# A state-space scan kernel: three levels of accumulating DMA in the state sum, and TensorE's slots dealt anew

## The chip, the core and the metric

One core of a Trainium2 chip runs the whole program. Its engines are TensorE (PE), VectorE (DVE), ScalarE (ACT), GpSimd (POOL) and SyncE (SP), which works through DMA queues; each has its own instruction queue, runs it in order, and waits on semaphores for the others. The metric is the device time of the program in microseconds, from its first to its last instruction with what lies around it.

## What is computed

Two layers of a selective state-space block with residual, over one sequence of 4096 steps of 256 channels, then a layer norm and a mixture of experts. The change touches the state-space part:

```python
x = x + _block(_rmsnorm(x, norm_w[i]), ...)          # two layers
# in _block: in-projection, causal convolution of 4 taps, silu, x_proj to delta, B, C
dA = jnp.exp(delta[..., None] * -jnp.exp(a_log))     # 512 channels x 16 states
mi = ALPHA * delta[..., None] * Bm[:, :, None, :] * xb[..., None]
def scan_fn(carry, inp):
    v = BETA * v + mi_t
    h = dA_t * h + v
    y_t = jnp.einsum('ben,bn->be', h, C_t)           # the state sum
y = ys.transpose(1, 0, 2) + dp * xb                  # the skip term
y = y * jax.nn.silu(z)                               # the gate
return jnp.einsum('ble,de->bld', y, ow)              # the out-projection
```

All data is float32.

## The kernel before

The sequence is cut into 16 chunks of 256 steps per layer. In a chunk the 512 channels are 4 row blocks (`et`) of 128 partitions, and the 256 steps 4 blocks (`b`) of 64. A unit `u` is one pair, `et` outside and `b` inside: 16 units per chunk. `da[et]` holds, for each partition, 4 blocks x 16 states x 64 steps, first the decay factors, then the states, then the states times C.

What one unit passes through: ScalarE has written the decay factors (`exps(et, ...)`, line 504). TensorE writes the inputs of the recurrence to PSUM (`v_unit`, line 702, two matmuls of 512 columns, the halves of `pv[u % 2]`). VectorE adds the carried state (line 872) and scans both halves (line 878), then takes the end state (line 883, or 886 for the last block). GpSimd multiplies the states by C (`times_c`, line 964) and issues an accumulating DMA (line 969) that adds states 8 to 15 onto states 0 to 7 of that block. When the four blocks of an `et` have landed, TensorE sums the 8 states left and the skip term in PSUM `pY` (`n_sum`, lines 716 and 719), VectorE multiplies by silu(z) (`gate(et)`, line 897), and when all four `et` are gated, `out_proj` follows, two chunks later in the program.

Two units of PSUM exist, so the matmuls of unit u wait for the scan of unit u-2.

What sets the order: each engine has a table `items` written by hand. For TensorE, VectorE and GpSimd an entry names a slot (0 to 15), a kind and a function. TensorE runs `v_unit(u)` and then the entries of slot u; VectorE and GpSimd run the entries of slot u before their own unit. The kind says whose chunk it works on: `own` this one, `front` the next, `pre` the one after, `back` the previous, `late` the one before that. ScalarE's table is a plain list. `JOBS` and the functions `job_...` number the uses of the two PSUM tiles `pp`, in the order in which TensorE fills them, so that waits can be counted.

The step size of the next chunk goes round four engines: TensorE's `x_proj` (slot 4) and `dt_proj` (slot 5), ScalarE's `softplus_in` (lines 469 to 475), GpSimd's `step_size` (line 956, slot 6), ScalarE's logarithm `softplus_ln` (line 480), VectorE's `step_size` (lines 825 and 828, slot 7) and `step_input` (line 839, slot 8). `u_block(b)` (lines 683 and 688) and ScalarE's `ut_copy(b)` (line 489) then make the left factors of the next chunk's `v_unit`, and `moving(b)` (line 851) the right ones, from `b_transpose` (line 668). Line 865 forms the first state of a row block.

`da[et]` of the next chunk may be written by ScalarE once `nsum_done` counts that `et`; `xc` once `skip_done` does. SyncE loads `cb` (C spread over the partitions, 512 KB per block) and the inputs.

Of the kernel before, what the change touches and what calls it, by code (L numbers as in the profile page):

```python
# [23 lines left out]
ALU = mybir.AluOpType  # L24
# [9 lines left out]
N = 16  # L34
# [18 lines left out]
SPLIT = (0, 3, 6, N // 2)  # L53
# [46 lines left out]
def job_x(g, k, i):  # L100

    return JOBS * g + i + (1 if k == 0 else -1)
# [17 lines left out]
def job_u(g, k, b):  # L120

    return JOBS * g + b + (8 if k in (0, NC - 1) else 9)
# [7 lines left out]
def build_mamba(nc, ins, seq):  # L130

    with ExitStack() as ctx:
# [6 lines left out]
        def sem(name):  # L139
# [63 lines left out]
            "halo_set", "padded", "rest_copied", "skip_set", "waited_sp", "waited_pe", "waited_pool",  # L203
            "skip_done")}
        cb_loaded = [sem(f"cb_loaded{b}") for b in range(NB)]
        halves_added = [sem(f"halves_added{b}") for b in range(NB)]
# [141 lines left out]
        def _(act):  # L348
# [173 lines left out]
            def conv_in(g, c, cc):  # L522
                for f in (x_norm, xnT_scale, halo_front, xb_copy(0), xb_copy(1), halo_keep, conv_out(0),
                          conv_out(1)):
                    f(g, c, cc)

            def front(g, c, cc):
                conv_in(g, c, cc)
                for f in (xc_silu, exp_ln, dbc_copy, softplus_in, softplus_ln):
                    f(g, c, cc)  # L530
                for b in range(NB):
# [5 lines left out]
            items = [("own", exps(2, 0, 8)),  # L537
# [15 lines left out]
                     ("front", ut_copy(0)),  # L553
                     ("front", exps(0, 4, 8)),
                     ("front", ut_copy(1)),
                     ("front", exps(0, 8, 12)),
                     ("front", ut_copy(2)),
                     ("front", exps(0, 12, N)),
                     ("front", ut_copy(3)),
                     ("front", exps(1, 0, 4)),  # L560
                     ("pre", halo_front),
                     ("pre", xb_copy(0)),
                     ("pre", xb_copy(1)),
                     ("pre", halo_keep),
                     ("front", exps(1, 4, 8)),
                     ("pre", conv_out(0)),
                     ("front", exps(1, 8, N)),
                     ("pre", conv_out(1))]
# [15 lines left out]
        def _(pe):  # L584
# [40 lines left out]
            def conv(i):  # L625
                def f(g, c, cc):
                    slot = ring(job_conv(g, c, i), job_conv(0, c, i))
                    pe.wait_ge(s["halo_done"], g + 1)
                    pe.wait_ge(s["proj_read"], job_x(g, c, i) + 1)
                    for e in range(2):  # L630
                        et = 2 * i + e
                        for k in range(TAPS):
                            mm = pe.matmul(pp[slot][:, e, :], wdiag[:, et, k, :], xb[:, et, k:k + TC],  # L633
                                           start=(k == 0), stop=(k == TAPS - 1))
                    mm.then_inc(s["proj_done"], 1)
                return f
# [69 lines left out]
            def n_sum(et, part):  # L706


                def f(g, c, cc):
                    if part == 0:  # L710
                        if c or et:
                            pe.wait_ge(s["gate_done"], ET * g + et)
                        for b in range(NB):
                            pe.wait_ge(halves_added[b], 16 * (ET * g + et + 1))
                        take_waits(pe, s["waited_pe"])
                        pe.matmul(pY[:, 0:TC], skip[:, et, :], xc[c % 2][:, et, :], start=True, stop=False
                                  ).then_inc(s["skip_done"], 1)
                    for n in range(SPLIT[part], SPLIT[part + 1]):
# [835 lines left out]
```

## Time and profile before

| | us |
|---|---|
| median of 3 runs | 3228.54 |
| lowest and highest | 3228.17, 3234.21 |
| the profiled execution | 3228.59 |
| its span, first to last instruction | 3226.8 |
| TensorE busy in the span | 2696.2 |
| VectorE busy | 2128.3 |
| GpSimd busy | 1934.1 |
| ScalarE busy | 1633.0 |

The scan of both layers fills the span to about 2710 us; the experts follow. A line of the timeline gives the start, the duration, the engine, the line of the kernel and the operation, for several instructions in a row with their count, and in brackets the idle time of the engine before and what ended it. One float32 matmul leaves two records. A DMA record on GpSimd is the issue, not the transfer.

### The profile page before, as it was taken

Reading aid. Unit: us, or ns where it says so; the run is one execution under the profiler, and the core shown is the slowest. Engines: PE = TensorE matmul, PEld = TensorE weight load, DVE = VectorE, ACT = ScalarE, POOL = GpSimd, SP = SyncE. Lnnn points to the kernel's source line nnn. Section 1 sums busy time; section 2 is a strip of 40 time slices with the busy share of each in tenths; the row PEclk is TensorE's granted clock in tenths of the full one; section 3 lists DMA queues with packets and bytes.
Section 4 is the critical chain, followed back from the end, with each engine's and each line's share of the span. In section 5 each row is a group of like instructions: output and inputs, shape, how many; then the busy total and the mean of one; then the engine's idle time right before and its main releaser. Section 6 shows DMA issues by size and latency. Waiting matters only on the chain. (4 is left out here: it accounts for less than half of the span.)

```text
span 3226.8 us, 36010 instructions
## 1 busy us (share of the span) xinstructions
PE 2696.2 (84%) x9828; PEld 1729.3 (54%) x9828; DVE 2128.3 (66%) x3013; ACT 1633.0 (51%) x3709; POOL 1934.1 (60%) x1197
## 2 busy tenths in 40 slices
PE   2899999999999998758999999999999985417993
PEld 1455555555555555435555555555555543414662
DVE  1677777777777778617777777777777784581113
ACT  4665566555666556156656555566666540102221
POOL 0477667667666677607766676676776773004662
PEclk9999999999999999979999999999999997557997
DMA  6244444444444444314444444444444444502544
GB/s 189 40 89 91 89 91 93 91 89 94 91 93 92 90 85 95 70 61 85 87 91 89 90 90 88 90 90 91 88 91 88 87 93 111 168 1 66 104 97 124
DMA packets 164356, 293.82 MB, mean 91 GB/s; under 512 B 18480, under 2 KB 76848, under 8 KB 163824
## 3 DMA queue, kind: packets, MB, share of 16 engines
q0 software_dynamic: 86096, 154.71, 27.6%
q1 hardware_dynamic: 74000, 133.55, 13.1%
q10 hardware_dynamic: 4128, 4.19, 0.4%
q14 instruction: 97, 0.79, 0.1%
q8 instruction: 35, 0.57, 0.1%
HBM read 132.48 MB, written 34.08 MB: 52 GB/s over the span
## 5 line engine op out<-in xcount | busy, mean ns | idle before, releaser
L964 POOL TENSOR_TENSOR da<-da,cb 128x1024 f32<-128x1024 f32 x512 | 1297.3, 2534 | 460.7 <-DVE first L883 252.2
L878 DVE TENSOR_TENSOR_SCAN da<-da,pv 128x512 f32<-128x512 f32 x1024 | 1193.9, 1208 | 17.7
L702 PE MATMUL pv<-mv,ut 128*128 128x512 f32 x2048 | 1036.5, 628 | 155.6 <-DVE da L878 155.5
L504 ACT ACTIVATE da<-dl,rate 128x256 f32<-128x256 f32 x2048 | 853.9, 496 | 89.3 <-PE pY L719 83.8
L702 PEld LDWEIGHTS pv<-mv,ut 128*128 128x128 f32 x2048 | 380.6, 196 | 574.7 <-DVE da L878 298.9
L969 POOL DMA_DIRECT2D da<-da x512 | 448.9, 877 | 333.2 <-POOL da L964 314.6
L719 PE MATMUL pY<-da,ident 128*128 128x256 f32 x2048 | 510.6, 383 | 0.0
L719 PEld LDWEIGHTS pY<-da,ident 128*128 128x128 f32 x2048 | 394.0, 192 | 161.7 <-issue 119.6
L872 DVE TENSOR_TENSOR pv<-pv,first 128x16 f32<-128x16 f32 x512 | 91.3, 178 | 445.9 <-PE pv L702 430.1
L489 ACT ACTIVATE ut<-pp 80x512 f32<-80x512 f32 (+1 forms) x128 | 76.0, 594 | 390.6 <-PE pp L688 389.2
L612 PE MATMUL pp<-xnT,w_in 128*128 128x256 f32 x1024 | 246.0, 390 | 3.7 <-ACT xnT L403 3.7
L612 PEld LDWEIGHTS pp<-xnT,w_in 128*128 128x128 f32 x1024 | 200.5, 196 | 60.7 <-issue 29.2
L633 PE MATMUL pp<-tmp,wdiag 128*128 128x256 f32 x1024 | 231.0, 378 | 0.0
L851 DVE TENSOR_TENSOR mv<-tri,pD 64x1024 f32<-64x1024 f32 x128 | 153.9, 1206 | 84.6 <-PE pD L668 84.6
L633 PEld LDWEIGHTS pp<-tmp,wdiag 128*128 128x128 f32 x1024 | 193.7, 189 | 27.5
L865 DVE TENSOR_TENSOR first<-a,hlast 128x16 f32<-128x16 f32 x128 | 152.4, 1191 | 15.9 <-ACT da L511 15.1
L436 ACT ACTIVATE tmp<-pp,prm 128x256 f32<-128x256 f32 x128 | 53.8, 471 | 194.9 <-PE pp L633 194.9
L825 DVE SCALAR_TENSOR_TENSOR tmp<-tmp 128x1024 f32<-128x1024 f32 x32 | 76.3, 2386 | 113.4 <-ACT tmp L480 113.4
L1478 POOL DMA_INDIRECT xa<-x_table,token_e x8 | 7.8, 977 | 225.8 <-DVE token_e L1411 223.7
L956 POOL TENSOR_TENSOR dl<-dl,tmp 128x1024 f32<-128x1024 f32 x32 | 84.6, 2644 | 93.2 <-ACT tmp L473 93.2
L688 PE MATMUL pp<-ut,mv 128*16 128x512 f32 x252 | 139.2, 635 | 1.2 <-ACT ut L489 0.9
L1472 POOL DMA_INDIRECT x_total<-xb,token_e x64 | 100.2, 1565 | 57.3 <-DVE xb L1429 24.6
(153 smaller groups left out, 2616.8 us busy)
## 6 DMA issues: line engine op xcount, KB each, us to landing
da<-da POOLq DMA_DIRECT2D x512, 256.0 KB, 3.3
cb<-c_rows SPq DMA_DIRECT2D x128, 512.0 KB, 4.1
x_in<-seq SPq DMA_DIRECT2D x32, 256.0 KB, 2.7
xo<-seq SPq DMA_DIRECT2D x32, 256.0 KB, 3.1
seq<-xo SPq DMA_DIRECT2D x32, 256.0 KB, 2.2
w<-in_w SPq DMA_DIRECT2D x16, 512.0 KB, 6.1
da<-in_x ACTq DMA_DIRECT2D x2, 2048.0 KB, 21.9
xa<-in_x SPq DMA_DIRECT2D x4, 1024.0 KB, 5.7
```

What stands on the lines that cost most here:

```text
L504: ins_ = act.activation(da[et][:, :, n, :], dl[q][:, et, :].rearrange("p (b t) -> p b t", b=NB), ACT.Exp, scale=rate[:, et, n:n + 1])
L612: mm = pe.matmul(pp[slot][:, e, :], w_in[:, k, m:m + P], xnT[q][:, k, :], start=(k == 0), stop=(k == DK - 1))
L633: mm = pe.matmul(pp[slot][:, e, :], wdiag[:, et, k, :], xb[:, et, k:k + TC], start=(k == 0), stop=(k == TAPS - 1))
L688: mm = pe.matmul(flat[slot][BT:BT + N, :], mv[from_q][from_b][:, :, BT - 1], ut[from_q][from_b][:], start=True, stop=True)
L702: mm = pe.matmul(pv[u % 2][:, h * HN:(h + 1) * HN, :], ut[q][b][:, et * P:(et + 1) * P], mv[q][b][:, h * HN:(h + 1) * HN, :], start=True, ...
L719: mm = pe.matmul(pY[:, 0:TC], ident[:], da[et][:, :, n, :], start=False, stop=(n == SPLIT[3] - 1))
L851: dve.tensor_tensor(mv[q][b][0:BT, :, :], tri[:].rearrange("p (o t) -> p o t", o=1).broadcast_to([BT, N, BT]), bT.rearrange("p (n o) -> p ...
L865: dve.tensor_tensor(first[:, et, :], a0[et][:, 0, :], hlast[:, et, :], ALU.mult).then_inc(s["first_done"], 1)
L878: dve.tensor_tensor_scan(a[:, to], a[:, to], v[:, to], 0.0, ALU.mult, ALU.add).then_inc(s["scan_done"], 1)
L964: pool.tensor_tensor(h, h, cb[:, b, :], ALU.mult).then_inc(s["p_done"], 1)
L969: pool.dma_start(da[et][:, b, 0:N // 2, :], da[et][:, b, N // 2:N, :], accum_op=ALU.add).then_inc(halves_added[b], 16)
L1472: pool.indirect_dma_start(total, bass.IndirectOffsetOnAxis(ap=token_e[q][:, g:g + 1], axis=0), oe[q][:, g, :], None, compute_op=ALU.add).t ...
```

## The change

- **Halves.** The accumulating DMA of line 969 now covers two blocks and is issued after units with odd `b` only.
- **Quarters and eighths.** Two new functions on GpSimd, `add_quarters(et)` and `add_eighths(et)`, add states 4 to 7 onto 0 to 3 and then 2 and 3 onto 0 and 1, for all four blocks of an `et` in one DMA each. Each waits for the landing of the level before.
- **TensorE.** `n_sum(et)` sums 2 states in place of 8, and is one entry in place of three. The skip term is a function of its own. The convolution is four entries in place of two.
- **The tables** of TensorE, VectorE, ScalarE and GpSimd are dealt anew; `step_size` moves from slot 6 to 7 on GpSimd and from 7 to 8 on VectorE, `dt_proj` from 5 to 6, and ScalarE's `softplus_ln` stands behind `exps(3, 0, 4)` and `exps(3, 0, 4)` behind `softplus_in`.

```diff
-SPLIT = (0, 3, 6, N // 2)
+LEFT = 2
...
-                     ("own", exps(3, 0, 4)),
                      ("front", softplus_in),
                      ("late", square),
+                     ("own", exps(3, 0, 4)),
+                     ("front", softplus_ln),
                      ("own", exps(3, 4, 8)),
-                     ("front", softplus_ln),
+                     ("pre", xnT_scale),
                      ("own", exps(3, 8, N)),
-                     ("pre", xnT_scale),
...
+            def skip_term(et):
+                def f(g, c, cc):
+                    if c or et:
+                        pe.wait_ge(s["gate_done"], ET * g + et)
+                    pe.matmul(pY[:, 0:TC], skip[:, et, :], xc[c % 2][:, et, :], start=True, stop=False
+                              ).then_inc(s["skip_done"], 1)
+                return f
+            def n_sum(et):
+                def f(g, c, cc):
+                    pe.wait_ge(s["eighths_added"], 16 * (ET * g + et + 1))
+                    for n in range(LEFT):
                         mm = pe.matmul(pY[:, 0:TC], ident[:], da[et][:, :, n, :], start=False,
-                                       stop=(n == SPLIT[3] - 1))
-                    if part == 2:
-                        mm.then_inc(s["nsum_done"], 1)
+                                       stop=(n == LEFT - 1))
+                    mm.then_inc(s["nsum_done"], 1)
...
-            items = [(0, "back", n_sum(2, 2)),
...
+            items = [(0, "front", conv(3)),
...
+                     (2, "back", n_sum(2)),
...
+                     (8, "back", n_sum(3)),
...
+                     (10, "own", n_sum(0)),
...
+                     (14, "own", n_sum(1)),
...
                 pool.tensor_tensor(h, h, cb[:, b, :], ALU.mult).then_inc(s["p_done"], 1)
+                if b % 2 == 0:
+                    return
+                h2 = b // 2
                 pool.wait_ge(s["p_done"], NU * g + u + 1)
                 if c or et:
-                    pool.wait_ge(halves_added[b], 16 * (ET * g + et))
+                    pool.wait_ge(halves_added[h2], 16 * (ET * g + et))
                 take_waits(pool, s["waited_pool"])
-                pool.dma_start(da[et][:, b, 0:N // 2, :], da[et][:, b, N // 2:N, :], accum_op=ALU.add
-                               ).then_inc(halves_added[b], 16)
-
-            items = [(6, "front", step_size)]
+                to = da[et][:, b - 1:b + 1, :, :]
+                pool.dma_start(to[:, :, 0:N // 2, :], to[:, :, N // 2:N, :], accum_op=ALU.add
+                               ).then_inc(halves_added[h2], 16)
+
+            def add_quarters(et):
+                def f(g, c, cc):
+                    for h2 in range(2):
+                        pool.wait_ge(halves_added[h2], 16 * (ET * g + et + 1))
+                    if c or et:
+                        pool.wait_ge(s["quarters_added"], 16 * (ET * g + et))
+                    take_waits(pool, s["waited_pool"])
+                    pool.dma_start(da[et][:, :, 0:N // 4, :], da[et][:, :, N // 4:N // 2, :], accum_op=ALU.add
+                                   ).then_inc(s["quarters_added"], 16)
+                return f
+            def add_eighths(et):
+                def f(g, c, cc):
+                    pool.wait_ge(s["quarters_added"], 16 * (ET * g + et + 1))
+                    if c or et:
+                        pool.wait_ge(s["eighths_added"], 16 * (ET * g + et))
+                    take_waits(pool, s["waited_pool"])
+                    pool.dma_start(da[et][:, :, 0:N // 8, :], da[et][:, :, N // 8:N // 4, :], accum_op=ALU.add
+                                   ).then_inc(s["eighths_added"], 16)
+                return f
+
+            items = [(2, "back", add_quarters(3)),
+                     (6, "own", add_quarters(0)),
+                     (7, "front", step_size),
+                     (10, "own", add_quarters(1)),
+                     (14, "own", add_quarters(2))]
+            items += [(3, "back", add_eighths(3)),
+                      (7, "own", add_eighths(0)),
+                      (11, "own", add_eighths(1)),
+                      (15, "own", add_eighths(2))]
```

The engine where most is added is GpSimd. In the rows of its queue a multiplication reads `TENSOR_TENSOR da<-da,cb`, `step_size` reads `dl<-dl,tmp`, and a DMA row gives partitions and elements. Before, slots 5 to 8, from the multiplication of unit 5:

```order
L964 TENSOR_TENSOR da1<-da1,cb 128x1024
L969 DMA da1<-da1 128x512
L955 REGISTER_ALU
L956 TENSOR_TENSOR dl0<-dl0,tmp1 128x1024
L961 REGISTER_ALU
L964 TENSOR_TENSOR da1<-da1,cb 128x1024
L969 DMA da1<-da1 128x512
L961 REGISTER_ALU
L964 TENSOR_TENSOR da1<-da1,cb 128x1024
L969 DMA da1<-da1 128x512
```

Every multiplication has its DMA, and `step_size` stands in slot 6. After, slots 5 to 7:

```order
L966 TENSOR_TENSOR da1<-da1,cb 128x1024
L972 ISA
L975 DMA da1<-da1 128x2x512
L987 DMA da0<-da0 128x4x256
L963 REGISTER_ALU
L966 TENSOR_TENSOR da1<-da1,cb 128x1024
L957 REGISTER_ALU
L958 TENSOR_TENSOR dl0<-dl0,tmp1 128x1024
L999 DMA da0<-da0 128x4x128
L963 REGISTER_ALU
L966 TENSOR_TENSOR da1<-da1,cb 128x1024
L975 DMA da1<-da1 128x2x512
```

Unit 6 has no DMA of its own now; the quarters of block 0 stand directly behind the halves of unit 5, and `step_size` has moved behind unit 6, with the eighths of block 0 behind it.

TensorE, slots 14 and 15 before (`pv` is the unit's matmuls, `pY` skip term and state sum, `pp<-tmp3,wdiag` the convolution):

```order
L716 MATMUL pY<-xc1,skip 128x256
L719 MATMUL pY<-da2,ident 128x256 x3
L633 MATMUL pp1<-tmp3,wdiag 128x256 x8
L701 REGISTER_ALU
L702 MATMUL pv1<-mv13,ut13 128x512
L701 REGISTER_ALU
L702 MATMUL pv1<-mv13,ut13 128x512
L719 MATMUL pY<-da2,ident 128x256 x3
L596 REGISTER_ALU
L633 MATMUL pp0<-tmp3,wdiag 128x256 x8
```

And after:

```order
L712 MATMUL pY<-xc0,skip 128x256
L720 REGISTER_ALU
L722 MATMUL pY<-da1,ident 128x256 x2
L630 REGISTER_ALU
L632 MATMUL pp1<-tmp3,wdiag 128x256 x4
L701 REGISTER_ALU
L702 MATMUL pv1<-mv03,ut03 128x512
L701 REGISTER_ALU
L702 MATMUL pv1<-mv03,ut03 128x512
L632 MATMUL pp1<-tmp3,wdiag 128x256 x4
L594 REGISTER_ALU
L632 MATMUL pp0<-tmp3,wdiag 128x256 x4
```

Slot 14 sums block 1 where it summed part of block 2, with 2 matmuls in all; the convolution stands in pieces of four, and its last piece has moved on to slot 0 of the next chunk.

## Rows read from the trace of the kernel before

**Rows 1.** The page: span, busy time of each engine, TensorE clock in 40 slices
```profile
span 3226.8 us, 36010 instructions
...
PE 2696.2 (84%) x9828; PEld 1729.3 (54%) x9828; DVE 2128.3 (66%) x3013; ACT 1633.0 (51%) x3709; POOL 1934.1 (60%) x1197
...
PEclk9999999999999999979999999999999997557997
```

**Rows 2.** Busy time (instructions) of each engine in one period, clock, DMA share, GB/s
```profile
989.40:1068.60 79.20, 73.60 (x266) 46.69 (x266) 60.36 (x80) 47.45 (x109) 55.29 (x34) 0.98 0.43 90
```

**Rows 3.** Timeline of GpSimd: start us, us, operation; the multiplication's group last
```profile
1002.34 2.67 POOL L956 TENSOR_TENSOR dl<-dl,tmp 128x1024 f32<-128x1024 f32 x1
...
1030.74 2.50 POOL L964 TENSOR_TENSOR da<-da,cb 128x1024 f32<-128x1024 f32 x1
...
1033.85 0.88 POOL L969 DMA_DIRECT2D da<-da  x1 [0.62 <-POOL da L964]
...
1034.46 2.66 POOL L964 TENSOR_TENSOR da<-da,cb 128x1024 f32<-128x1024 f32 x1
...
L964 POOL TENSOR_TENSOR da<-da,cb 128x1024 f32<-128x1024 f32 x17 | 42.6, 2505 | 14.7 <-DVE hlast L886 8.1 <-DVE first L883 6.4
```

**Rows 4.** Timeline of TensorE, slots 5, 10 and 11
```profile
995.45 1.89 PE L658 MATMUL pp<-dbc,w_dt 96*128 96x256 f32 x8
...
1017.57 2.24 PE L702 MATMUL pv<-mv,ut 128*128 128x512 f32 x4 [1.25 <-DVE da L878]
...
1025.24 1.46 PE L719 MATMUL pY<-da,ident 128*128 128x256 f32 x6
...
1026.53 0.60 PE L683 MATMUL pp<-ident,tmp 128*64 128x128 f32 x4
...
1028.04 1.98 PE L702 MATMUL pv<-mv,ut 128*128 128x512 f32 x4
```

**Rows 5.** Timeline of VectorE, step sizes of two chunks, units 7 and 8
```profile
927.02 2.45 DVE L825 SCALAR_TENSOR_TENSOR tmp<-tmp 128x1024 f32<-128x1024 f32 x1 [1.07 <-ACT tmp L480]
...
1001.16 1.21 DVE L851 TENSOR_TENSOR mv<-tri,pD 64x1024 f32<-64x1024 f32 x1 [2.74 <-PE pD L668]
...
1006.12 2.45 DVE L825 SCALAR_TENSOR_TENSOR tmp<-tmp 128x1024 f32<-128x1024 f32 x1 [1.07 <-ACT tmp L480]
...
1009.75 0.18 DVE L872 TENSOR_TENSOR pv<-pv,first 128x16 f32<-128x16 f32 x1
...
1012.50 1.23 DVE L839 SCALAR_TENSOR_TENSOR tmp<-dl,xc 128x1024 f32<-128x1024 f32 x1
...
1013.64 2.32 DVE L865 TENSOR_TENSOR first<-a,hlast 128x16 f32<-128x16 f32 x1
...
1016.08 0.18 DVE L872 TENSOR_TENSOR pv<-pv,first 128x16 f32<-128x16 f32 x1
```

**Rows 6.** GpSimd's issues: line 950 (64 rows), line 969 (min/median/max ns), line 1472
```profile
38.68 0.73 POOL L950 DMA_DIRECT2D seq<-in_x  x1 [34.15 <-DMA x_in<-seq]
...
L969 POOL DMA_DIRECT2D da<-da x289: 876/876/902, 900.5 to 2398.8; - x145
...
3169.18 1.56 POOL L1472 DMA_INDIRECT x_total<-xb,token_e  x1 [0.31 <-issue]
```

**Rows 7.** DMA over 4 us with one accumulation: slices; packets, MB, share; landing us
```profile
DMA  0000000000000000399999999989993100000000
...
q0 software_dynamic: 144, 0.26, 38.1%
...
da<-da POOLq DMA_DIRECT2D x1, 256.0 KB, 3.3
```

**Rows 8.** The same over 4 us, one accumulation of 1 KB rows into DRAM
```profile
q0 software_dynamic: 144, 0.13, 29.0%
```

**Rows 9.** DMA issues from 1034 to 1046 us, beside the loads of cb
```profile
da<-da POOLq DMA_DIRECT2D x4, 256.0 KB, 5.0
```

**Rows 10.** Timeline of VectorE at the end of layer 0
```profile
1362.35 0.42 DVE L897 TENSOR_TENSOR y<-pY,sz 128x256 f32<-128x256 f32 x1 [11.75 <-PE pY L719]
```

More of the change, by code:

```diff
@@ L623, in x_part, with conv @@
                 return f
-            def conv(i):
+            def conv(et):
                 def f(g, c, cc):
[L627 to L635, printed above, removed]
+                    i, e = divmod(et, 2)
+                    slot = job_conv(0, c, i) % 2
+                    if e == 0:
+                        ring(job_conv(g, c, i), 2 + slot)
+                        pe.wait_ge(s["halo_done"], g + 1)
+                        pe.wait_ge(s["proj_read"], job_x(g, c, i) + 1)
+                    for k in range(TAPS):
+                        mm = pe.matmul(pp[slot][:, e, :], wdiag[:, et, k, :], xb[:, et, k:k + TC],
+                                       start=(k == 0), stop=(k == TAPS - 1))
+                    if e == 1:
+                        mm.then_inc(s["proj_done"], 1)
                 return f
@@ L743, in front @@
             def front(g, c, cc):
-                for f in (x_transpose, x_part(0), x_part(1), conv(0), conv(1), x_proj, dt_proj, b_transpose):
+                for f in (x_transpose, x_part(0), x_part(1), conv(0), conv(1), conv(2), conv(3), x_proj, dt_proj,
+                          b_transpose):
                     f(g, c, cc)
@@ new lines, in _ @@
+            items = [(0, "front", conv(3)),
+                     (2, "back", skip_term(2)),
+                     (2, "back", n_sum(2)),
+                     (2, "own", z_part(0)),
+                     (3, "back", skip_term(3)),
+                     (3, "own", z_part(1)),
+                     (4, "late", out_proj(0)),
+                     (5, "late", out_proj(1)),
+                     (5, "front", x_proj),
+                     (6, "front", dt_proj),
+                     (8, "back", n_sum(3)),
+                     (7, "front", b_transpose),
+                     (8, "pre", x_transpose),
+                     (10, "own", skip_term(0)),
+                     (10, "own", n_sum(0)),
+                     (10, "front", u_block(0)),
+                     (10, "pre", x_part(0)),
+                     (11, "front", u_block(1)),
+                     (12, "front", u_block(2)),
+                     (12, "pre", x_part(1)),
+                     (13, "front", u_block(3)),
+                     (14, "own", skip_term(1)),
+                     (14, "own", n_sum(1)),
@@ L979, in main, with post @@
                     times_c(g, c, u)
-            layers(pool, lambda l: None, step_size, main, lambda g, c, cc: None)
+            def post(g, c, cc):
+                add_quarters(3)(g, c, cc)
+                add_eighths(3)(g, c, cc)
+            layers(pool, lambda l: None, step_size, main, post)
 def build_experts(nc, ins, x0, x2, out):
```

99 lines of the change are left out of this document (32 added, 67 removed).

## The prediction

> **What bounds the kernel now.** The page first: TensorE is busy 84% of the span, VectorE 66%, GpSimd 60%, and its clock row stands at 9 tenths wherever the scan runs [rows 1]. Both layers repeat one chunk of 256 steps; one period runs from one step-size instruction of VectorE (line 825) to the next, 927.02 to 1006.12, which is 79.1 us [rows 5]. In such a period TensorE is busy 73.6 us, VectorE 60.4, GpSimd 55.3 at a granted clock of 0.98 [rows 2]. So the question is which ring of waits closes a period, and the timelines give it. I call A(u) the moment when VectorE starts unit u (line 872), and P(u) that when TensorE starts its matmuls for it. P(u) needs the first half of the scan of unit u-2, some 1.4 us after A(u-2). From P(10) at 1017.57 TensorE hardly waits until the next chunk's b_transpose; then VectorE takes over with moving(0), unit 6, step_size, unit 7, step_input and the start of unit 8, and frees P(10) again 1.5 us after A(8) [rows 4, 5]. TensorE's part is some 63 us, VectorE's 16.
>
> **What the change takes from TensorE.** A matmul over 256 columns costs 0.43 us (three in 1.29) [rows 4]. Per chunk 4 x 6 = 24 go, 10.3 us; the rest is dealt to other slots. From P(10) to the end of dt_proj in slot 6 there then stand 13 units of 2 x 0.86, 3 sums of 2 x 0.43, 4 skip terms of 0.43, 4 u_blocks of 1.51 and 12 groups of four matmuls (x_part, z_part, conv, out_proj, x_proj, dt_proj): 22.4 + 2.6 + 1.7 + 6.0 + 20.8 = 53.5 us, and 1.5 more, since the same count for the kernel before gives 61.3 where the timeline has 62.8 (1017.57 to the end of b_transpose, one period after 1001.2) [rows 4, 5]. From the end of dt_proj (995.45 and 1.73) to line 825 ScalarE's softplus, GpSimd's step_size and the logarithm take 8.9 us, line 825 and 828 take 3.6, the first state of row block 2 (line 865) 1.3, and P(10) follows 1.5 after A(8) [rows 4, 5]. This **TensorE ring** is 70.4 us, 8.7 less than today. VectorE's work does not change (60.4). If nothing else closed later, the gain would be 30 periods x 8.7 = 261 us.
>
> **What it adds to GpSimd.** Issues stay 16 per chunk: 8 of two blocks (256 rows of 2 KB), 4 of quarters (512 rows of 1 KB), 4 of eighths (512 of 512 B), where there were 16 of 128 rows. Two things are not in the trace: the issue of so many rows, and their transfer.
> Issue: 64 rows took 0.73 us, 128 rows 0.88 [rows 6]. The line through both gives 0.0023 us a row: 1.17 us for 256 and 1.77 for 512. From below it costs what it costs now, 0.88; from above it grows in proportion, 1.75 and 3.51. I take the line, since the two rows are the only pair that differ in count; that one is DRAM to DRAM is its weakness.
> Transfer: one DMA of 128 rows of 2 KB kept the engines busy 1.5 us of its 3.3 to landing (38.1% of 4 us x 16, 0.19 us per row on its engine) [rows 7]; beyond issue and transfer 0.9 us are left. Half-size rows cost at least half, 0.095; the nearest measured ones, 1 KB rows added into DRAM, 29.0% of 4 us x 16 for 128 rows, 0.145 at most, 0.13 counting all 144 packets [rows 8]. 32 rows per engine are then 3.0 to 4.1 us. I take 3.3, nearer the lower, for rows inside SBUF. Halves of two blocks take 3.1.
> A DMA issue on GpSimd stops its multiplications. The queue runs in order: what stands behind quarters and eighths are the multiplications, behind these the next step_size, for which ScalarE's logarithm and VectorE wait.
>
> **The GpSimd ring, which I expect to decide.** add_quarters(0) stands right behind the halves of unit 5, and likewise after units 9, 13 and 1, so its transfer queues behind 3.1 us of halves. It lands 1.17 + 0.9 + 3.1 + 3.3 = 8.5 us after their issue began, 7.0 after its own (which starts 1.17 + 0.3 later). add_eighths comes one multiplication later, and waits for that landing at the head of the queue: 7.0 - (1.77 - 0.27 + 2.51) = 3.0 us. Step by step from A(8):
> - until the multiplication of unit 9 can start: two units of 2.7 and step_input of 1.2 on VectorE, 6.65 [rows 5];
> - 14 multiplications (units 9 to 15, 0 to 6) of 2.51: 35.1 [rows 3];
> - 7 issues of halves, 0.62 for the multiplication's end and 1.17, of which 0.27 overlaps the next multiplication in the 3 that no quarters follow (1034.46 starts before 1033.85 + 0.88 ends): 11.7 [rows 3];
> - 4 issues of quarters, 0.31 between two issues [rows 6] and 1.77 - 0.27: 7.2;
> - 3 issues of eighths (slots 11, 15, 3), each 3.0 of waiting and 1.5: 13.5;
> - step_size 2.67, logarithm 1.1, line 825 and 828 3.6, line 865 1.3: 8.7 [rows 3, 5].
> Sum 82.9 us against 79.1. GpSimd does not come to this today: 3.72 us per unit is under TensorE's pace [rows 3]. The stretch would be GpSimd's from unit 9 to step_size, with TensorE and VectorE idling. The sums of block 2 (slot 2) come late too, but hide under it: TensorE has 12 us to spare in this ring.
> At the end of each layer nothing covers the levels: VectorE waits 11.75 us for the last sum today [rows 10]. Halves, quarters and eighths one after the other, 5.2 + 6.0 + 4.4, and two matmuls replace 3.3 and nine: 8 us more, 16 for two layers.
> **Sum:** profiled execution 3228.6 us (median 3228.5), of it 30 periods closed by this ring: + 30 x 3.8 + 16 = 3358 us. Skip terms of their own, the split convolutions, xb_copy between ut_copies: no cost here, since they lie on engines with 8 us and more of slack; without that slack their order is the TensorE ring's above.
> Transfers beside the loads of cb land after 5.0 us rather than 3.3 [rows 9]; that falls on slots 14 and 15 and would add up to 1.7 a period. I leave it for the range.
>
> **A rule beside the rows.** GpSimd's issues of 128 rows last 876 to 902 ns in 289 cases, and the one of 64 rows 729 [rows 6]; so the count matters, and I keep the line. The Trainium skill (DMA: Bandwidth & Descriptors, anatomy of one DMA) calls descriptor generation small and says that many descriptors can be emitted before the incremental cost shows. By the rule, with my transfer time, an issue would stay at 0.88 and a period at 77.4 us, 3194 in all; the two rows speak against it as far as they go, and it is rival 1 with a cheaper transfer.
>
> **Rivals.**
> 1. Cheap issues, faster: 256 and 512 rows cost 0.88 like 128, and 1 KB rows half of 2 KB. Halves 9.7, quarters 3.7, eighths 3 x (3.6 + 0.6) = 12.6: 76.5 us, hence 3228.6 - 78 + 16 = 3167. For it: an issue may be mostly fixed cost, as 0.73 at 64 rows says. Against: both bounds must be met at once.
> 2. GpSimd keeps up, and the eighths have landed when their turn comes: the TensorE ring decides, 70.4 us, 3228.6 - 261 + 12 = 2980. For it: TensorE is the fullest engine now. Against: it needs waits of nothing where I find 3 us three times a period.
> 3. Slower by much: issue in proportion to rows, 4.1 us transfers: 15.8 + 14.2 + 18.0 in place of 32.4 make 98 us, 3830. It decides as soon as an issue of 512 rows is over 2.5 us. Against: 64 to 128 rows added 0.15, not 0.4.
> 4. The ring closes at 79: within 0.2% of today. It needs issues of about 1.0 and 1.2 us.
>
> **How the numbers follow.** Forecast's case (period 80 to 88, 3255 to 3510) 0.50; rival 1: 0.22; rival 2: 0.13; rival 3: 0.08; rival 4: 0.07. A measurement of this kernel tells some 0.2% from no change. Faster 0.34 (rivals 1 and 2 less what of them ends near today), same 0.07, slower 0.59. The range 3150 to 3540 takes in rivals 1 and 4 and the unknown costs, and leaves out rivals 2 and most of 3.
>
> **What would show it.** Right: GpSimd's accumulating DMAs of 512 rows last near 1.8 us; idle time before add_eighths released by the quarters' DMA, some 3 us, three times a chunk; VectorE waiting for the logarithm several us before line 825, TensorE busy under 80% of a period. Wrong: issues that stay at 0.9 us, no idle time before them, and a multiplication that waits for VectorE's hlast or first as today; then TensorE is still the engine that the others wait for. A granted clock that falls under 0.9 in the scan, with TensorE less busy, would be a cost that I count at nothing, since it is 9 tenths in slices with TensorE at 8 [rows 1].

## The result, and the profile after

| | before | after |
|---|---|---|
| median, us | 3228.36 (4 runs) | 3443.57 (4 runs) |
| lowest and highest | 3227.74, 3234.21 | 3441.50, 3448.69 |
| ratio, 95% interval | | 1.0665, 1.0646 to 1.0683 |
| the profiled execution | 3228.59 | 3448.69 |
| period, step_size to step_size on GpSimd | 79.1 | 84.7 (83.0 to 86.6) |
| from the last step_size of layer 0 to the first of layer 1 | 174.0 | 206.0 |

The changed kernel is 6.7% slower: 215 us, where 130 were forecast. The page of the changed kernel, with the lines that answer to [rows 1], and the accumulating queue:

```profile
span 3446.9 us, 32854 instructions
...
PE 2482.3 (72%) x8292; PEld 1499.8 (44%) x8292; DVE 2545.0 (74%) x3013; ACT 1637.7 (48%) x3709; POOL 2121.7 (62%) x1197
...
PEclk8989988899898988869888889998988886556997
...
q0 software_dynamic: 217168, 255.37, 48.5%
```

TensorE lost 214 us of work and is the fullest engine no more; VectorE, with the same instructions, gained 417 us of busy time. No engine is over 74%, so this is a ring of waits and not a full engine. The page's costliest groups of the changed kernel (count, then busy us and mean ns, then idle time before and who ended it) say where:

```profile
L966 POOL TENSOR_TENSOR da<-da,cb 128x1024 f32<-128x1024 f32 x512 | 1456.6, 2920 | 130.2 <-DVE first L885 127.0
...
L999 POOL DMA_DIRECT2D da<-da x128 | 164.5, 1285 | 518.9 <-DMA da<-da 506.2
L975 POOL DMA_DIRECT2D da<-da x256 | 306.9, 1199 | 168.1 <-POOL da L966 162.1
L885 DVE TENSOR_TENSOR first<-a,da 128x16 f32<-128x16 f32 x384 | 350.6, 913 | 13.1
...
L888 DVE COPY hlast<-da 128x16 f32<-128x16 f32 x128 | 298.6, 2333 | 4.4
```

GpSimd waits 506 us at line 999, the head of add_eighths, for the quarters' landing (3.95 us each of 128). Its multiplications, which in [rows 3] waited for VectorE's `first` and `hlast` 14.5 us in a period, now wait for VectorE 127 us in the whole span: GpSimd is behind VectorE. Here is the ring on GpSimd's timeline of the changed kernel, from the step_size of one chunk to that of the next:

```profile
1068.42 3.33 POOL L958 TENSOR_TENSOR dl<-dl,tmp 128x1024 f32<-128x1024 f32 x1
...
1085.02 2.36 POOL L966 TENSOR_TENSOR da<-da,cb 128x1024 f32<-128x1024 f32 x1 [0.55 <-DVE first L885]
1088.04 1.20 POOL L975 DMA_DIRECT2D da<-da  x1 [0.66 <-POOL da L966]
1088.79 1.77 POOL L987 DMA_DIRECT2D da<-da  x1
1089.78 3.16 POOL L966 TENSOR_TENSOR da<-da,cb 128x1024 f32<-128x1024 f32 x1
1096.85 1.27 POOL L999 DMA_DIRECT2D da<-da  x1 [3.90 <-DMA da<-da]
1097.66 2.85 POOL L966 TENSOR_TENSOR da<-da,cb 128x1024 f32<-128x1024 f32 x1
...
1117.81 1.30 POOL L999 DMA_DIRECT2D da<-da  x1 [5.05 <-DMA da<-da]
...
1129.91 1.28 POOL L987 DMA_DIRECT2D da<-da  x1
...
1137.45 1.28 POOL L999 DMA_DIRECT2D da<-da  x1 [3.88 <-DMA da<-da]
...
1149.98 3.21 POOL L966 TENSOR_TENSOR da<-da,cb 128x1024 f32<-128x1024 f32 x1
1152.29 3.20 POOL L958 TENSOR_TENSOR dl<-dl,tmp 128x1024 f32<-128x1024 f32 x1
```

Read it from 1085.02 (unit 9): halves, quarters behind them, one multiplication, then 3.90 us of nothing until the quarters have landed; the same at 1117.81 and 1137.45. From 1085.02 to 1152.29 GpSimd waits for no other engine, only for its own multiplications and DMAs. The windows of the changed kernel: the whole period (compare [rows 2]), TensorE's first 6.9 us after its long idle stretch, and the 63.6 us that follow, almost to the end of the period:

```profile
1068.42:1152.29 83.87, 65.31 (x217) 39.18 (x216) 76.77 (x81) 47.60 (x109) 61.26 (x35) 0.90 0.70 126
1079.77:1086.62 6.85, 6.85 (x17) 3.34 (x17) 6.21 (x9) 1.25 (x4) 5.08 (x3) 0.67 0.45 77
1086.62:1150.22 63.60, 56.35 (x197) 35.24 (x196) 58.12 (x65) 39.17 (x90) 46.09 (x28) 0.97 0.71 129
```

VectorE in the same place, its timeline, from unit 7 to A(8) in the words of the prediction:

```profile
1067.31 4.47 DVE L888 COPY hlast<-da 128x16 f32<-128x16 f32 x1
...
1072.86 1.23 DVE L827 SCALAR_TENSOR_TENSOR tmp<-tmp 128x1024 f32<-128x1024 f32 x1 [0.75 <-ACT tmp L480]
...
1075.27 2.88 DVE L867 TENSOR_TENSOR first<-a,hlast 128x16 f32<-128x16 f32 x1
1078.27 0.18 DVE L874 TENSOR_TENSOR pv<-pv,first 128x16 f32<-128x16 f32 x1
```

A copy of 16 elements per partition lasts 4.47 us here; the mean over the span is 2333 ns, where it was 230. And TensorE's timeline at P(10):

```profile
1079.77 3.78 PE L702 MATMUL pv<-mv,ut 128*128 128x512 f32 x4 [11.31 <-DVE da L880]
```

The wait for the scan, 1.25 us before the matmuls of unit 10 [rows 4], has grown to 11.31.

### The profile page after: what moved, and what is told of

It reads as the page before. It is cut to its first block and busy times, and to the rows that moved or that the text cites. A ratio compares the mean times of both kernels' runs of the same rounds, so it can differ in the third digit from the quotient of the medians.

```text
span 3446.9 us, 32854 instructions
## 1 busy us (share of the span) xinstructions
PE 2482.3 (72%) x8292; PEld 1499.8 (44%) x8292; DVE 2545.0 (74%) x3013; ACT 1637.7 (48%) x3709; POOL 2121.7 (62%) x1197
## 3 DMA queue, kind: packets, MB, share of 16 engines
q0 software_dynamic: 217168, 255.37, 48.5%
## 5 line engine op out<-in xcount | busy, mean ns | idle before, releaser
L966 POOL TENSOR_TENSOR da<-da,cb 128x1024 f32<-128x1024 f32 x512 | 1456.6, 2920 | 130.2 <-DVE first L885 127.0
L702 PE MATMUL pv<-mv,ut 128*128 128x512 f32 x2048 | 1074.0, 649 | 420.3 <-DVE da L880 420.1
L999 POOL DMA_DIRECT2D da<-da x128 | 164.5, 1285 | 518.9 <-DMA da<-da 506.2
L975 POOL DMA_DIRECT2D da<-da x256 | 306.9, 1199 | 168.1 <-POOL da L966 162.1
L885 DVE TENSOR_TENSOR first<-a,da 128x16 f32<-128x16 f32 x384 | 350.6, 913 | 13.1
L722 PE MATMUL pY<-da,ident 128*128 128x256 f32 x512 | 171.2, 466 | 221.7 <-DMA da<-da 221.7
L888 DVE COPY hlast<-da 128x16 f32<-128x16 f32 x128 | 298.6, 2333 | 4.4
L610 PE MATMUL pp<-xnT,w_in 128*128 128x256 f32 x1024 | 288.3, 432 | 3.7 <-ACT xnT L403 3.7
L722 PEld LDWEIGHTS pY<-da,ident 128*128 128x128 f32 x512 | 115.7, 235 | 270.7 <-DMA da<-da 239.1
L899 DVE TENSOR_TENSOR y<-pY,sz 128x256 f32<-128x256 f32 x128 | 53.7, 420 | 238.5 <-PE pY L722 238.4
L987 POOL DMA_DIRECT2D da<-da x128 | 222.0, 1734 | 8.8 <-DMA da<-da 8.7
L1472 DVE TENSOR_SCALAR xb<-pY,gate_e 128x256 f32<-128x256 f32 x56 | 24.5, 479 | 155.9 <-PE pY L1308 155.9
```

The lines of the kernel that those rows point to most:

```text
L610: mm = pe.matmul(pp[slot][:, e, :], w_in[:, k, m:m + P], xnT[q][:, k, :], start=(k == 0), stop=(k == DK - 1))
L702: mm = pe.matmul(pv[u % 2][:, h * HN:(h + 1) * HN, :], ut[q][b][:, et * P:(et + 1) * P], mv[q][b][:, h * HN:(h + 1) * HN, :], start=True, ...
L885: dve.tensor_tensor(first[:, et, :], a0[et][:, b + 1, :], h_end, ALU.mult).then_inc(s["h_done"], 1)
L888: dve.tensor_copy(hlast[:, et, :], h_end).then_inc(s["h_done"], 1)
L966: pool.tensor_tensor(h, h, cb[:, b, :], ALU.mult).then_inc(s["p_done"], 1)
L975: pool.dma_start(to[:, :, 0:N // 2, :], to[:, :, N // 2:N, :], accum_op=ALU.add).then_inc(halves_added[h2], 16)
```

## The experiments

The theory, **G** in the expectations: GpSimd's queue decides, because add_eighths waits at its head for a transfer; move or drop that wait and the time goes below that of the kernel before. Its rivals: what decides is the amount of work that came in, of VectorE's stretched instructions or of issues and transfers (**W**), or TensorE's new slots are at fault (**S**). A later expectation calls **P** the theory that VectorE's waits for GpSimd inside its instructions stand in the ring of the two-level kernel. Every edit below is made to the changed kernel; ratios are to the kernel before, run on the same chip. Differences in us compare medians of different sets of runs, in all of which the kernel before has a median between 3228 and 3230 us.

**Two levels.** The eighths go, and TensorE sums four states.

```diff
-LEFT = 2
+LEFT = 4
...
-                    pe.wait_ge(s["eighths_added"], 16 * (ET * g + et + 1))
+                    pe.wait_ge(s["quarters_added"], 16 * (ET * g + et + 1))
...
-            items += [(3, "back", add_eighths(3)),
-                      (7, "own", add_eighths(0)),
-                      (11, "own", add_eighths(1)),
-                      (15, "own", add_eighths(2))]
```

> Edit: the third level goes; quarters are the last, TensorE sums 4 states per row block in place of 2, slots as in the changed kernel. Theory G (GpSimd's ring: add_eighths waits at the head of its queue for the quarters' landing): three waits of about 4.3 us and three issues of 1.3 leave the ring, 83.9 - 16 = 68 us, so TensorE's ring decides, 70.4 + 3 sums x 2 x 0.43 = 73 us a period, total about 3110 us, faster than both kernels. Theory W (it is the amount of work: transfers, port waits of VectorE beside GpSimd's multiplications): a quarter of the added DMA time goes, period 80 or more, 3330 or more. Theory S (TensorE's new slots are at fault): no change but for 8 more matmuls a chunk, 3440 or more.

3091.66 us, ratio 0.9574 (0.9559 to 0.9590): 4.3% faster than the kernel before. The period is 74.0 us. TensorE's timeline and a window behind it, two-level kernel:

```profile
1029.72 3.78 PE L702 MATMUL pv<-mv,ut 128*128 128x512 f32 x4 [7.39 <-DVE da L880]
```

```profile
1029.72:1037.22 7.50, 7.50 (x18) 4.50 (x19) 5.24 (x8) 1.03 (x4) 5.57 (x2) 0.60 0.16 27
1037.22:1089.00 51.78, 51.78 (x187) 32.83 (x187) 40.67 (x60) 32.93 (x76) 38.52 (x22) 1.00 0.72 136
```

In both windows TensorE's busy time equals the window: with GpSimd's wait gone it works without a gap for 59.3 of the 74.0 us, and the rest is the way of the step size round the other engines. So its ring closes the period, as rival 2 had it. What follows: the third level and its wait cost 352 us, and removing them costs TensorE only 2 more matmuls per sum.

**Late eighths.** The same three levels, each add_eighths one slot later.

```diff
-            items += [(3, "back", add_eighths(3)),
-                      (7, "own", add_eighths(0)),
-                      (11, "own", add_eighths(1)),
-                      (15, "own", add_eighths(2))]
+            items += [(4, "back", add_eighths(3)),
+                      (8, "own", add_eighths(0)),
+                      (12, "own", add_eighths(1)),
+                      (0, "back", add_eighths(2))]
```

> Edit: each add_eighths stands one slot later on GpSimd (4, 8, 12 and 0 of the next chunk in place of 3, 7, 11, 15), all work the same. Theory G: two multiplications and a halves issue now cover the quarters' landing, the waits of 4.3 us shrink to under 1, the ring falls to 71 to 74 us, total 3110 to 3170 us. Theory W: all transfers and issues are still there, so 3400 to 3450 us. Theory S: 3440 us. If the sums then wait for later eighths on TensorE, this shows as its wait for the DMA in slots 2 and 14.

3234.93 us (10 runs), ratio 1.0013 (0.9998 to 1.0028), period 78.6: 209 us back, but not the 3110 to 3170 expected. GpSimd's wait has gone (14.3 us in the span, from 506). Other engines now wait instead, as the timeline of this kernel shows for the sum in slot 14:

```profile
1051.78 2.07 PE L722 MATMUL pY<-da,ident 128*128 128x256 f32 x4 [4.19 <-DMA da<-da]
...
1053.99 0.42 DVE L899 TENSOR_TENSOR y<-pY,sz 128x256 f32<-128x256 f32 x1 [5.74 <-PE pY L722]
```

TensorE's sum comes before the eighths have landed, and VectorE's gate waits for the sum. These waits are not new. In the span TensorE waits 206 us for the eighths, and 222 in the changed kernel; VectorE waits 301 us for the sums, and 238 in the changed kernel. There they stood beside GpSimd's longer ring; here nothing longer covers them. I had moved the level and left its consumer where it was.

**Small adds.** Quarters and eighths of block 0 alone, 128 rows each; the sums of blocks 1 to 3 lack the states of these levels.

```diff
-                    pool.dma_start(da[et][:, :, 0:N // 4, :], da[et][:, :, N // 4:N // 2, :], accum_op=ALU.add
+                    pool.dma_start(da[et][:, 0:1, 0:N // 4, :], da[et][:, 0:1, N // 4:N // 2, :], accum_op=ALU.add
...
-                    pool.dma_start(da[et][:, :, 0:N // 8, :], da[et][:, :, N // 8:N // 4, :], accum_op=ALU.add
+                    pool.dma_start(da[et][:, 0:1, 0:N // 8, :], da[et][:, 0:1, N // 8:N // 4, :], accum_op=ALU.add
```

> Edit: add_quarters and add_eighths cover only the first of the four blocks (128 rows in place of 512), so the output of the other blocks leaves states out of the sum; issues, waits and order stay. Theory G: the quarters land 2.5 to 4 us earlier, issues last 0.9 in place of 1.3, so the waits at add_eighths are 1 us or less and the period is 71 to 74 us, 3110 to 3170. If instead the number of issues and their place count and not how long they take: over 3350. Theory S: 3440.

3170.96 us (one run), 1 us above the range expected; the period is 76.2 where 71 to 74 were expected. The count of instructions, waits and their order is that of the changed kernel; the landing of the quarters falls to 5.1 us (from 7.5) and the wait at line 999 from 506 to 230 us, 1.8 each time where I expected 1 or less. So the price goes with the landing time. That the quarters still take 5.1 us at a quarter of the size would fit the halves queued in front of them; late quarters, below, test that.

**One level.** Halves alone, TensorE sums eight states, with the new slots.

```diff
-LEFT = 2
+LEFT = 8
...
-            items = [(2, "back", add_quarters(3)),
-                     (6, "own", add_quarters(0)),
-                     (7, "front", step_size),
+            items = [(7, "front", step_size)]
...
```

> Edit: only the halves are left (two blocks per DMA), TensorE sums 8 states per row block in one piece, in the new slots. This is the change of tables alone with the old amount of TensorE work. Theory G: no wait at the head of GpSimd's queue is left, TensorE's ring decides with 6 more matmuls in each of 3 sums, 70.4 + 7.7 = 78 us, total 3200 to 3240 us, about the kernel before. Theory S: the new slots cost by themselves, 3350 or more.

3195.50 us, ratio 0.9902 (0.9885 to 0.9918), period 78.4; the range expected began at 3200. Halves of two blocks and the new slots are worth 1% by themselves; the loss is not theirs.

**Late sums.** Late eighths, and now the consumers one slot later as well.

```diff
-                     (2, "back", n_sum(2)),
...
-                     (3, "back", skip_term(3)),
+                     (3, "back", n_sum(2)),
...
+                     (4, "back", skip_term(3)),
...
-                     (14, "own", n_sum(1)),
+                     (15, "own", n_sum(1)),
...
-            items = [(2, "back", gate(2)),
+            items = [(3, "back", gate(2)),
...
-                      (14, "own", gate(1))]
+                      (15, "own", gate(1))]
```

> Edit: add_eighths one slot later on GpSimd as in e2_late_eighths, and now TensorE's sums of blocks 1 and 2 also one slot later (15 and 3 in place of 14 and 2), with their gates on VectorE and skip_term(3) (slot 4). Work the same. e2 came to 3235 us with GpSimd's waits gone, but with 5 to 8 us of waiting for the eighths on TensorE in slots 14 and 2 of a period. Theory G, extended (the three levels one after the other take longer than the slots leave; whoever stands in front of them waits): one slot is 3.4 to 4 us, so both waits shrink to about 1 us and the period comes to 74 to 75, total 3110 to 3150 us. Theory W (amount of transfers: DMA engines 74% busy): 3220 or more, with landings that stay late.

3093.36 us, ratio 0.9594 (0.9570 to 0.9619), period 73.6; it is 17 us below the range expected. The page of this kernel has the same packets and bytes on the accumulating queue as the changed kernel, and its timeline what is left of the waits, on GpSimd and on TensorE:

```profile
q0 software_dynamic: 217168, 255.37, 55.4%
```

```profile
1064.17 1.30 POOL L999 DMA_DIRECT2D da<-da  x1 [2.77 <-DMA da<-da]
...
1069.88 1.13 PE L722 MATMUL pY<-da,ident 128*128 128x256 f32 x4 [1.62 <-DMA da<-da]
```

Nothing was taken away: the same 217,168 packets, the same arithmetic, 350 us less. The order is the cause, and neither the amount of DMA traffic nor the number of issues. The waits that are left are longer than the 1 us expected. In the span TensorE waits 92 us for the eighths, and VectorE 148 us for the sums.

**Two levels, step_size first.** The two-level kernel with step_size in slot 6, ahead of unit 6's multiplication.

```diff
                      (6, "own", add_quarters(0)),
-                     (7, "front", step_size),
+                     (6, "front", step_size),
```

> Edit: e1_two_levels with GpSimd's step_size ahead of the multiplication of unit 6 in place of behind it. In e1 the ring is TensorE's, 74.7 us, and contains this: softplus is ready about 1.5 us before step_size starts, since a multiplication of 3.4 us stands ahead. Theory G with its second ring: step_size starts when ScalarE is ready, the ring is 1.5 to 2 us shorter, total 3030 to 3050 us. Against: GpSimd then idles until ScalarE is ready and its multiplications come later; if quarters or sums then wait, 3092 or more.

3086.17 us, ratio 0.9551 (0.9534 to 0.9568), the lowest ratio here, though 36 us above the range expected; the period stayed at 74. VectorE's timelines of the two-level kernel and of this one at the same place:

```profile
1020.45 2.80 DVE L888 COPY hlast<-da 128x16 f32<-128x16 f32 x1
...
1024.33 2.43 DVE L827 SCALAR_TENSOR_TENSOR tmp<-tmp 128x1024 f32<-128x1024 f32 x1 [0.75 <-ACT tmp L480]
```

```profile
1019.25 2.79 DVE L888 COPY hlast<-da 128x16 f32<-128x16 f32 x1
...
1022.29 3.26 DVE L827 SCALAR_TENSOR_TENSOR tmp<-tmp 128x1024 f32<-128x1024 f32 x1
```

The logarithm no longer keeps VectorE waiting (no bracket in the last row), but line 827 grew from 2.43 to 3.26 us, and from 2356 to 2999 ns in the mean: part of the wait became duration.

**Late quarters.** Late eighths, with quarters one slot later too, away from the halves.

```diff
-            items = [(2, "back", add_quarters(3)),
-                     (6, "own", add_quarters(0)),
+            items = [(3, "back", add_quarters(3)),
                      (7, "front", step_size),
-                     (10, "own", add_quarters(1)),
-                     (14, "own", add_quarters(2))]
+                     (7, "own", add_quarters(0)),
+                     (11, "own", add_quarters(1)),
+                     (15, "own", add_quarters(2))]
```

> Edit: e2_late_eighths with add_quarters one slot later too (3, 7, 11, 15), so that quarters do not stand behind a halves DMA issued 1.5 us before. This looks at the prediction's term for the queue: the quarters' landing, 7.5 to 7.9 us from issue in the changed kernel and e2, should fall to 1.3 + 0.9 + 3.3 = 5.5 us where the halves are out of the way. The eighths stand one slot behind the quarters and behind a multiplication, halves issue and multiplication, so GpSimd should not wait. Total about that of e2, 3200 to 3280 us, since the levels together end no earlier than there. If the landing stays at 7.5, it is the rows' own transfer and not the queue.

3305.88 us (one run), period 80.5. It is slower than with late eighths alone, and 26 us above the range expected. The chain's end moved later: TensorE waits 263 us in the span for the eighths, from 206, and GpSimd 107 us at line 999, where I expected no wait. Its use is the landing of the quarters; the first line is of the changed kernel, the second of this one (least, median and most over 128 transfers):

```profile
DMA to landing us min/median/max: 5.4/7.5/10.9
```

```profile
DMA to landing us min/median/max: 5.4/5.7/10.2
```

Directly behind halves the quarters land 1.8 us later, in the median, than with a multiplication between.

**Three levels and two levels, hlast by a reduction.** VectorE's stretched copy of the end state in a form with one input and no copy mode, on the changed kernel and on the kernel with step_size first.

```diff
-                    dve.tensor_copy(hlast[:, et, :], h_end).then_inc(s["h_done"], 1)
+                    dve.tensor_reduce(hlast[:, et, :], da[et][:, b, :, BT - 1:BT], AXX, ALU.add
+                                      ).then_inc(s["h_done"], 1)
```

> Edit: the changed kernel, but VectorE's copy of the last state (hlast, 128x16) is a tensor_reduce over one element. In the changed kernel this copy lasts 2.3 us in the mean, up to 4.5, against 0.18 alone: it waits while GpSimd multiplies. Theory G: GpSimd's ring decides, VectorE's copy is late beside it, so the total moves by under 1% (3410 to 3450 us). Theory W (VectorE's waits for GpSimd are what makes the change slow): 4 copies x 2.1 us x 32 chunks = 270 us are to be had, 3200 to 3300 us. If the new instruction waits as the copy did, nothing moves and its duration shows it.

> Edit: e6_two_levels_step_first with the same tensor_reduce in place of the copy. e6 took the logarithm off VectorE's path, and yet its period stayed at 74.1 us as e1's 74.0: the copy (2.79 us) and line 827 (3.26 against 1.23) then filled the time, both while GpSimd multiplied. Theory P (VectorE's instruction waits for GpSimd's stand in the ring now): the copy's 2.6 us go, of which line 827 gives some back as it still waits for the multiplication; period 72 to 73.5, total 3030 to 3075. Against: line 827 just waits until the same multiplication ends, 3080 to 3090.

3454.44 us, ratio 1.0701 (1.0683 to 1.0719), and 3086.17 us, ratio 0.9561 (0.9548 to 0.9574): no gain in either. The first is 4 us above the range of G and the second inside that of the case against P. Groups of the changed kernel with the reduction:

```profile
L867 DVE TENSOR_TENSOR first<-a,hlast 128x16 f32<-128x16 f32 x128 | 209.0, 1633 | 15.8 <-ACT da L511 8.9 <-DVE hlast L888 6.6
...
L827 DVE SCALAR_TENSOR_TENSOR tmp<-tmp 128x1024 f32<-128x1024 f32 x32 | 39.2, 1225 | 228.9 <-ACT tmp L480 228.9
```

The reduction itself takes 180 ns in the mean, where the copy took 2333. The time saved reappears: line 867 lasts 1633 ns in place of 573, and the wait for the logarithm is 228.9 us in place of 109.2, or 3.7 us more per chunk. So the stretched copy had filled time in which VectorE would have waited for GpSimd anyway.

That settles the copy, not the other stretched instructions: line 885 lasts 897 ns in the mean here and 913 in the changed kernel. Against W as a whole speak other numbers. With small adds VectorE is busy 2440.6 us, so 312 of the 417 us that it gained are still there, and yet the time is 3170.96 us (one run). Late sums has 68 us more VectorE work than late eighths (2191.7 and 2124.0) and is 142 us faster. And in the timeline above GpSimd waits for no instruction of VectorE from 1085.02 to 1152.29.

**Late sums, step_size first.** The late-sums kernel with step_size in slot 6, as above.

> Edit: e5_late_sums (three levels, eighths and sums one slot later) with step_size ahead of the multiplication of unit 6, as e6 has it. If the step size's chain stood in e5's ring, 1.5 us a period or 45 us go (3050). As e6 showed that VectorE's waits for GpSimd take that back, I expect only the layers' ends: 3080 to 3095.

3101.32 us, ratio 0.9603 (0.9589 to 0.9618), 6 us above the range expected: no gain over late sums (0.9594), as the step size taken earlier left the period where it was with two levels.

## Why the prediction was right, and which terms were off

**The step that decides** was named: add_eighths at the head of GpSimd's queue, with multiplications and the next step_size behind it. Late eighths and late sums take most of that wait off the queue and leave all the work in; they give 209 and 350 us back. Of the signs named, two came out: idle time before add_eighths that the quarters' DMA ends (3.9 to 5.05 us, for some 3), three times a chunk, and TensorE busy 78% of the period (65.31 of 83.87 us). Issues of 512 rows near 1.8 us came out only where one stands behind another.

**The ring, term by term.** The prediction's sum against the period of the changed kernel shown above, where the multiplication of unit 9 starts at 1085.02 and A(8) is 1078.27. The recorded duration of a multiplication needs care. One with nothing ahead of it lasts 2.35 us. One that starts while an issue still lasts is longer by what is left of that issue: at 1089.78 it is 3.16 us, and 0.78 of it lie before the end of the issue of 1088.79; at 1097.66 it is 2.85, with 0.46 of the issue of 1096.85. In the span, 126 multiplications behind quarters and 126 behind eighths last 3.35 and 2.85 us in the median, and 2.38 in both groups when that part is taken off. So the last column counts it as issue. Its last multiplication also has the 0.9 us by which it reaches past the start of step_size.

| term | forecast | by recorded starts | issues to their end |
|---|---|---|---|
| A(8) to the multiplication of unit 9 | 6.65 | 6.75 | 6.75 |
| 14 multiplications | 35.1 | 38.2 | 33.3 |
| 7 halves | 11.7 | 10.4 | 11.7 |
| 4 quarters | 7.2 | 3.4 | 6.5 |
| 3 eighths with their waits | 13.5 | 15.3 | 16.7 |
| step_size to A(8) | 8.7 | 9.85 | 8.95 |
| sum | 82.9 | 83.9 | 83.9 |

The sum is 1.0 us off in this period and 1.8 in the mean of 28 (84.7). It is that close in part by luck, since terms off by more cancel.
- *Waits were priced too low, by 3.8 us.* They are 3.90, 5.05 and 3.88, 12.8 in all, against 9.0. The transfers take 2.1 of it. From the issue of the halves to the landing of the quarters it is 8.8, 10.0 and 8.8 us, where I had 8.5; why the second is longer was not looked into. The other 1.7 is GpSimd's: it reaches the wait 4.9 us after the halves' issue began, where I had 5.5. The transfers by themselves were sized well (halves 5.2 as forecast; quarters by themselves 5.4 to 5.7, forecast 6.0).
- *Multiplications were priced too high, by 1.8 us.* They take 2.38 each and not 2.51, since my 2.51 was a mean over rows some of which already held the rest of an issue. Late eighths, with a mean of 2600 ns where the changed kernel has 2920, fits this: its multiplications wait 438 us for other engines, and by then the issue ahead has ended.
- *Issues were priced too high, by 1.3 us.* The line through 64 and 128 rows gave 1.17 us for 256 and 1.77 for 512. Measured are 1.20 and, alone in the queue, 1.28 (1129.91); 1.77 stands in rows where it begins before the last issue has ended. The Trainium skill's sentence that incremental descriptors hardly show (DMA: Bandwidth & Descriptors, anatomy of one DMA) agrees from 256 to 512 rows (0.08 us), less so from 128 to 256 (0.88 to 1.20).

The last two give back 3.1 of the 3.8 us. A part of this is no luck: the wait ends with the transfers, so whatever the queue does faster between the halves' issue and the wait, the wait gets longer by. That is the 1.7 us.

**VectorE's work does not change** was wrong: 76.8 us busy in a period and not 60.4. Most of it cost nothing, since GpSimd does not wait for it in its stretch of the ring, and the copy's part, when taken away, turns up as waiting or in another instruction. One stretched instruction stands in the ring: line 867 behind the step size, 2.88 us here where I had 1.3. Lines 827 and 830 gave the difference back, with 2.4 us in place of 3.6. One sign was misleading. I expected VectorE to wait several us for the logarithm; it waited 0.75, behind a copy of 4.47. With the reduction the expected wait appears.

**The layers' ends** are half of the 90 us by which the profiled execution is above the sum of 3358. 28 whole periods at 5.7 us more make 159 of the 220 us between the profiled executions; the crossing from layer 0 to 1 is 32 more, and 29 are left, for the end of layer 1 above all. I had 114 for the periods and 16 for the ends, so both are 45 too low. The 8 us for one end were also added up wrongly: 5.2 + 6.0 + 4.4 and two matmuls in place of 3.3 and nine make 9.3. VectorE and GpSimd of the changed kernel at the end of layer 0, against [rows 10]:

```profile
1456.13 0.42 DVE L899 TENSOR_TENSOR y<-pY,sz 128x256 f32<-128x256 f32 x1 [10.23 <-PE pY L722]
...
1472.57 0.42 DVE L899 TENSOR_TENSOR y<-pY,sz 128x256 f32<-128x256 f32 x1 [10.41 <-PE pY L722]
```

```profile
1449.77 1.29 POOL L999 DMA_DIRECT2D da<-da  x1 [3.91 <-DMA da<-da]
...
1459.59 1.29 POOL L987 DMA_DIRECT2D da<-da  x1 [4.36 <-DMA da<-da]
1465.64 1.27 POOL L999 DMA_DIRECT2D da<-da  x1 [4.76 <-DMA da<-da]
```

Two waits of 10 us stand where one of 11.75 was. The sum of block 2 is late too (its eighths are issued at 1449.77 only), and unit 15's multiplication, halves and the rest of the chain come behind it. From the last unit's scan to the next layer's norm it is 15.9 us more (43.3 for 27.4), where I had 8. Nearly all of the other 16 lie before that scan: the last chunk makes no new step sizes, so in the kernel before it took 105 us from its last step_size to the last scan, and now 121: the wait in GpSimd's queue holds in every chunk. I had priced that stretch at a period's 3.8.

**The rivals.** Rival 1 had its first premise, cheap issues, in part right (1.20 and 1.28 us for its 0.88), and was still wrong in sign: it needed short transfers at once, or the wait takes back what the issues save. Rival 4 named issues of 1.0 and 1.2 us, near the measured ones, and fails by the same waits. Rival 2, the TensorE ring, holds in the two-level and the late-sums kernel: 74.0 and 73.6 us where 70.4 were worked out. In the two-level kernel 2.6 of the difference are the two more matmuls in each of three sums, by the 0.43 us of [rows 4]. The clock, which I counted at nothing, costs some 3 us there: in the 7.50 us after the idle stretch the granted clock is 0.60, so 0.4 x 7.5 us are lost, and four records last 3.78 us where they last 1.88 at 1.00. So other terms of that ring are some 2 us shorter than worked out; they were not taken apart. In the late-sums kernel the clock is 0.75 in the same stretch, and TensorE also waits 1.62 us for the eighths. In the changed kernel the low clock costs nothing that the timeline shows, since GpSimd waits for no other engine from 1085.02 on.

## What to carry to other kernels

A chain of transfers issued from an in-order queue needs two distances: from each level to the next at least its landing time, counted with what is queued before it, and the same from the last level to whoever uses the result. Before adding a wait to such a queue, ask what stands behind the waiting instruction; here it was the start of the next chunk. And see whether the last level pays: two levels in the slots of the changed kernel (3092 us) gave what three levels gave with later slots (3093).

## What the runs showed of the hardware

- **GpSimd's DMA issue by rows:** 0.86 us for 128 rows inside SBUF (small adds), 1.20 for 256, 1.28 for 512. The next multiplication starts on the record 0.76 and 0.80 us after an issue of 256 and 512 rows begins, but it is longer by what is left of the issue: 2.38 us of it lie behind the issue's end, and 2.35 is its duration with nothing ahead. So the two records overlap and the work does not.
- **Landing of accumulating DMAs inside SBUF:** 3.3 us for 128 rows of 2 KB [rows 7], 5.2 for 256 of 2 KB, 5.4 to 5.7 for 512 of 1 KB, 4.2 for 512 of 512 B. Eighths, with half the bytes of quarters, land only 1.2 to 1.5 us sooner.
- **VectorE's small instructions beside GpSimd's multiplications:** the 16-element copy lasts 0.18 us by itself. The one of 4.47 us ends at 1071.78, just when step_size ends (1068.42 + 3.33). Line 867 behind the step size (2.88 us, 1075.27) ends just when the multiplication that starts with it does. The Trainium skill (SBUF — State Buffer, Who interferes with whom) has copies in a two-port mode, and instructions with two SBUF inputs, contend with GpSimd, and reductions never. The rows agree for all three (copy, lines 867 and 827, and the reduction's 180 ns).
- **TensorE's clock after an idle stretch:** after 7.39 us (two levels) and 11.31 us (changed kernel) without matmuls the granted clock was 0.60 and 0.67 over the next 7.5 and 6.9 us, a mixture in which the lower of its two levels, 1.2 and 2.4 GHz, has the larger part; then it was 1.00 and 0.97. In late sums it was 0.75 over 7.5 us after an idle stretch of 7.16. In the row after the idle stretch four records last 3.78 us, against 1.88 later.
